# Cross-attention on one core: a new opening, and probabilities turned by VectorE and DRAM instead of TensorE

## The diff under test

The turning of the probabilities: units 0 to 15 stay on TensorE. From unit 16 on VectorE transposes within 32x32 blocks, SyncE stores the result to a scratch in DRAM in four transfers and fetches it back in one with the blocks' places exchanged; GpSimd, not VectorE, takes the remainder of these units. The opening: ScalarE normalises the context (VectorE half of the last tile), gate and mask are loaded behind the weights, the first two pairs of x are loaded during the K products, v_out has two buffers, and the first splits of M are made while M is still being formed. The last addition and store are halved.

```diff
-    PROBS = 12
+    PROBS = 8
+    TURNED = 2
+    BY_KEY = 4
+    Q32 = 32
+    ON_PE = 16
+    p_scr = nc.dram_tensor("p_scratch", [8 * ROUNDS - ON_PE, P, 4, P], F32, kind="Internal").ap()
...
-        v_out = at("v_out", 48, [P, 2, CT, HD], F32R)
+        v_out = [at("v_out0", 32, [P, 2, CT, HD], F32R), at("v_out1", 96, [P, 2, CT, HD], F32R)]
...
-                return (-1, -1, -1, -1, 0, 0, 1, 1, 2, 2, 4, 4, 5, 5)[q]
+                return (-1, -1, -1, -1, -1, -1, 1, 1, 2, 2, 3, 3, 4, 4)[q]
...
-        MAX, EXP, SUM = 0, 2, 4
+        MAX, EXP, SUM, TURN, FETCH, AHEAD = 0, 2, 4, 6, 8, 11
...
@@ sync
-            sp.dma_start(mask_u8[:], mask.partition_broadcast(P)).then_inc(consts_in, 16)
             for w in range(16):
                 load_weight(w)
-            load_x(0)
+            sp.dma_start(gate_s[:], gate.partition_broadcast(P)).then_inc(gate_in, 16)
+            sp.dma_start(mask_u8[:], mask.partition_broadcast(P)).then_inc(mask_in, 16)
...
+                if kind == "K" and half == 0 and c in (5, 7):
+                    load_x((c - 5) // 2)
-                if (kind, half, c) == ("V", 1, 1):
+                if (kind, half, c) == ("V", 1, 0):
                     store_v(0)
...
+            def store_p(u):
+                v = u - ON_PE
+                sp.wait_ge(turned, v + 1)
+                to = p_scr[v].rearrange("(h k) i n -> k h i n", h=4)
+                for i in range(4):
+                    sp.dma_start(to[:, :, i, :], p_turned[v % TURNED][i * Q32:(i + 1) * Q32, :].rearrange(
+                        "k (h n) -> k h n", h=4)).then_inc(p_stored[v % TURNED], 16)
+
+            def fetch_p(u):
+                v = u - ON_PE
...
+                elif v >= BY_KEY:
+                    sp.wait_ge(p_lo_made, u - BY_KEY + 1)
+                sp.wait_ge(p_stored[v % TURNED], 64 * (v // TURNED + 1))
+                sp.dma_start(by_key(u), p_scr[v].rearrange("p i n -> p (i n)")).then_inc(p_in[v % BY_KEY], 16)
...
+                for u in units(soft_slot, z - TURN):
+                    if u >= ON_PE:
+                        store_p(u)
+                for u in units(soft_slot, z - FETCH):
+                    if u >= ON_PE:
+                        fetch_p(u)
...
@@ gpsimd
+            def split_p_lo(u):
+                pool.wait_ge(p_hi_made, u + 1)
...
+                nc.gpsimd.tensor_tensor(p_parts[:, u % 2, 1, :], by_key(u), p_parts[:, u % 2, 0, :].bitcast(F32),
+                                        ALU.subtract).then_inc(p_lo_made, 1)
...
@@ scalar
+            def normalise_context(i):
+                act.wait_ge(neg_mean_made, i + 1)
+                n = D if i < CT - 1 else HD
+                nc.scalar.activation(ctx_n[:, i, 0:n], ctx_n[:, i, 0:n], ACT.Identity, bias=neg_mean[:, i:i + 1],
+                                     scale=rstd[:, i:i + 1]).then_inc(normed if i < CT - 1 else last_normed, 1)
...
             def split_p_hi(u):
-                act.wait_ge(p_transposed, u + 1)
+                wait_by_key(act, u)
...
-                nc.scalar.copy(p_parts[:, u % 2, 0, :], banks[:, 6, :]).then_inc(p_hi_made, 1)
+                nc.scalar.copy(p_parts[:, u % 2, 0, :], by_key(u)).then_inc(p_hi_made, 1)
...
@@ vector
-            def normalise_context(i):
...
+            def turn_blocks(u):
+                v = u - ON_PE
+                dve.wait_ge(probs_done, u + 1)
+                wait(dve, p_stored[v % TURNED], 64 * (v // TURNED))
...
+                nc.vector.transpose(p_turned[v % TURNED][:].rearrange("p (h t k) -> p h t k", h=4, t=4),
+                                    prob(u).rearrange("p (t h k) -> p h t k", h=4, t=4)).then_inc(turned, 1)
...
-            add_out(2 * ROUNDS - 1, P4)
+            for g in range(2):
+                add_last(g)
...
@@ tensor
-                    for u in units(turn_at, 4 * (2 * s + g) + c):
-                        transpose_p(u)
+                    for u in units(values_at, 4 * (2 * s + g) + c + 11):
+                        if u < ON_PE:
+                            transpose_p(u)
```

More of the change, by code:

```diff
@@ L66, in xattn_kernel @@
         b_raw = at("b_raw", 112, [P, 3, HC, HD])
-        a_sum = at("a_sum", 136, [P, 2, HC, 2, P])
-        xq = at("xq", 144, [P, 3, HC, HT])
+        xq = at("xq", 136, [P, 3, HC, HT])
+        a_sum = at("a_sum", 160, [P, 2, HC, 2, P])
         a_ring = at("a_ring", 168, [P, 2, 2, HC, 2, P], F32R)
@@ L73, in xattn_kernel @@
         v_diag = at("v_diag", 120, [P, 2, NC, P], F32R)
-        probs = [at("probs0", 200, [P, 9, HT]), at("probs1", 128, [P, 3, HT])]
+        probs = at("probs", 200, [P, PROBS, HT])
+        p_turned = [at("p_turned0", 216, [P, HT]), at("p_turned1", 128, [P, HT])]
+        p_by_key = at("p_by_key", 130, [P, BY_KEY - 1, HT])
         wo_quarter = at("wo_quarter", 200, [P, 2, 4, QW])
@@ L80, in xattn_kernel @@
         w_raw = [at("w_raw0", 0, [P, 8, HD]), at("w_raw1", 200, [P, 8, HD])]
-        w_ring = at("w_ring", 16, [P, 8, 2, HD], F32R)
-        k_half = [at(f"k_half{h}", 48 + 16 * h, [P, 2, HC, B * S], F32R) for h in range(2)]
-        v_out = at("v_out", 48, [P, 2, CT, HD], F32R)
+        k_half = [at(f"k_half{h}", 32 - 16 * h, [P, 2, HC, B * S], F32R) for h in range(2)]
+        w_ring = at("w_ring", 48, [P, 8, 2, HD], F32R)
+        v_out = [at("v_out0", 32, [P, 2, CT, HD], F32R), at("v_out1", 96, [P, 2, CT, HD], F32R)]
         a_parts = at("a_parts", 80, [P, 2, NC, B * S], F32R)
@@ L108, in xattn_kernel @@
         consts_in = sem("consts_in")
+        gate_in = sem("gate_in")
+        mask_in = sem("mask_in")
         ident_zero = sem("ident_zero")
@@ L117, in xattn_kernel @@
         rstd_made = sem("rstd_made")
+        neg_mean_made = sem("neg_mean_made")
         normed = sem("normed")
+        last_normed = sem("last_normed")
         a_transposed = sem("a_transposed")
@@ L169, in xattn_kernel @@
         p_transposed = sem("p_transposed")
+        turned = sem("turned")
+        p_stored = sems("p_stored", TURNED)
+        p_in = sems("p_in", BY_KEY)
         p_hi_made = sem("p_hi_made")
@@ L330, in soft_slot @@
         def soft_slot(u):
-            return turn_at(u) // 4 - 11
+            return split_slot(u) - AHEAD
         def units(when, now):
@@ L336, in prob, with by_key, wait_by_key @@
         def prob(u):
-            i = u % PROBS
-            return probs[i // 9][:, i % 9, :]
+            return probs[:, u % PROBS, :]
+        def by_key(u):
+            if u < ON_PE:
+                return banks[:, 6, :]
+            i = (u - ON_PE) % BY_KEY
+            return p_by_key[:, i - 1, :] if i else p_by_key0[:]
+        def wait_by_key(eng, u):
+            if u < ON_PE:
+                eng.wait_ge(p_transposed, u + 1)
+            else:
+                eng.wait_ge(p_in[(u - ON_PE) % BY_KEY], 16 * ((u - ON_PE) // BY_KEY + 1))
         block = ctx.enter_context(nc.Block())
@@ L394, in store_v @@
                     sp.dma_start(v_scr[part, :, half * HD:(half + 1) * HD].rearrange("(i p) n -> p i n", p=P),
-                                 v_out[:, part].bitcast(F32)).then_inc(v_stored[half], 16)
+                                 v_out[half][:, part].bitcast(F32)).then_inc(v_stored[half], 16)
             for i in range(CT):
@@ L417, in _ @@
             sp.wait_ge(b22_in[1], 16)
-            load_x(1)
+            load_x(2)
             store_v(1)
-            load_x(2)
             def load_s(u):
@@ L426, in load_s @@
                         sp.wait_ge(wo_split_stored[i], 16 * ((WO_PIECES + 2 - i) // 3))
-                elif u == 9:
-                    sp.wait_ge(b_lo_made, 14 * B)
+                elif u >= PROBS + ON_PE:
+                    sp.wait_ge(turned, u - PROBS - ON_PE + 1)
                 elif u >= PROBS:
@@ L491, in slot @@
                 if g == 0:
+                    for w in wo_pieces(s - 1):
+                        store_wo_split(w)
                     y = 2 * (n + 1)
@@ L537, in slot @@
                         load_v(m // 2 + 1, j // 2)
-                for u in range(UNITS):
-                    if soft_slot(u) - 4 == z:
-                        load_s(u)
+                for u in units(soft_slot, z - TURN):
[4 more added lines that the diff above has]
+                        fetch_p(u)
+                for u in units(soft_slot, z + 3):
+                    load_s(u)
             for z in range(2 * STEPS):
@@ L546, in _ @@
                         load_wo_part(i // 4, i % 4)
-            after_product(2 * ROUNDS - 1, P4)
-            for s in q_stored:
-                sp.wait_ge(s, 16 * 2 * ROUNDS)
+            for g in range(2):
+                n, q = 2 * ROUNDS - 1, TARGET[P4]
+                sp.wait_ge(added, 3 * ROUNDS + 7 * ROUNDS - 1 + g + 1)
+                sp.dma_start(quad_rows(out, n, q)[:, g], c_out[:, q, g]).then_inc(q_stored[q], 16)
+            for q in range(4):
+                sp.wait_ge(q_stored[q], 16 * (2 * ROUNDS + (1 if q == TARGET[P4] else 0)))
         @block.gpsimd
@@ L562, in _ @@
```

(136 more changed lines are left out.)

27 lines of the change are left out of this document (17 added, 10 removed).

## The program it belongs to

```python
# x (8, 1024, 1024), audio_kv (8, 64, 1024), 16 heads of 64, mask all ones; float32
a = layer_norm(audio_kv, gamma, beta)
Q = heads(hidden_states @ Wq.T); K = heads(a @ Wk.T); V = heads(a @ Wv.T)
scores = einsum('bhtd,bhsd->bhts', Q, K) * 64 ** -0.5
attn = softmax(where(mask, scores, -inf))
out = heads_joined(einsum('bhts,bhsd->bhtd', attn, V)) @ Wo.T
return hidden_states + tanh(gate) * out
```

## Where the time went without the edit

| | before |
|---|---|
| median of 3 runs | 1558.48 us |
| profiled execution: time | 1557.27 us |
| profiled execution: span | 1555.5 us |
| TensorE matmul busy | 1525.8 us, 98% |
| VectorE busy | 1125.5 us, 72% |
| ScalarE busy | 887.6 us, 57% |
| GpSimd busy | 355.7 us, 23% |
| mean DMA rate | 186 GB/s |
| chain that ended last | PE 88%, DMA 4%, DVE 3% |

### One profiled run, no edit

One profiled execution on the slowest core, in us unless ns is written; L12 is line 12 of the kernel. 1 busy time (PEld: TensorE's weight loads), 2 busy tenths in 40 slices (PEclk: granted clock), 3 DMA queues, 4 the chain that ended last, 5 costly groups with the idle time before them and its releaser, 6 DMA issues.

```text
span 1555.5 us, 20337 instructions
## 1 busy us (share of the span) xinstructions
PE 1525.8 (98%) x7072; PEld 1241.6 (80%) x7072; DVE 1125.5 (72%) x1347; ACT 887.6 (57%) x1890; POOL 355.7 (23%) x252
## 2 busy tenths in 40 slices
PE   7999899999999999999999999999999999999998
PEld 5666678888888788887888888888888888888887
DVE  6444878787878787879767777767777777777643
ACT  3555545454545455547766666666666666666521
POOL 5343000000000000001233344433344332444320
PEclk9999999999999999999999999999999999999999
DMA  7699765666565656556689344553445534445321
GB/s 252 204 360 392 275 216 201 199 215 214 186 223 191 208 188 211 203 176 194 211 291 289 105 140 139 160 164 110 129 126 159 170 124 125 118 145 167 109 95 68
DMA packets 225077, 289.77 MB, mean 186 GB/s; under 512 B 28240, under 2 KB 112336, under 8 KB 224976
## 3 DMA queue, kind: packets, MB, share of 16 engines
q1 hardware_dynamic: 224976, 288.48, 56.6%
HBM read 168.89 MB, written 116.39 MB: 183 GB/s over the span
## 4 chain that ended last, share of the span: by engine, by line
PE 88%; DMA 4%; DVE 3%; ACT 1%; issue 1%; SPq 1%; POOL 0%; ACTq 0%; DVEq 0%
PE banks L1035 28%; PE banks L1037 27%; PE banks L1036 27%; PE banks L1103 4%; PE banks L1064 3%; DMA wo_split_scratch<-wo_ring 1%; DMA xq<-x_t 1%; DMA m_scratch<-m_stage 1%; DVE parts L882 1%; DMA s_scratch<-c_out 1%; DVE a_ring L876 1%; DMA c_out<-x 0%; ACT probs L737 0%; ACT a_ring L677 0%; DVE b_raw L902 0%
## 5 line engine op out<-in xcount | busy, mean ns | idle before, releaser
L1035 PE MATMUL banks<-parts,a_ring 128*128 128x512 f32 x1792 | 711.5, 397 | 10.4 <-DVE a_ring L876 8.3
L1037 PE MATMUL banks<-parts,a_ring 128*128 128x512 f32 x1792 | 700.2, 391 | 0.0
L1036 PE MATMUL banks<-parts,a_ring 128*128 128x512 f32 x1792 | 698.7, 390 | 0.0
L1035 PEld LDWEIGHTS banks<-parts,a_ring 128*128 128x128 f32 x1792 | 337.1, 188 | 80.0 <-DVE a_ring L876 10.9
L1037 PEld LDWEIGHTS banks<-parts,a_ring 128*128 128x128 f32 x1792 | 336.6, 188 | 72.4
L1036 PEld LDWEIGHTS banks<-parts,a_ring 128*128 128x128 f32 x1792 | 337.5, 188 | 66.6
L965 DVE TENSOR_TENSOR c_out<-banks,c_out 128x1024 f32<-128x1024 f32 x160 | 195.6, 1223 | 148.0 <-PE banks L1037 142.5
L737 ACT ACTIVATE probs<-probs,neg_max 128x64 f32<-128x64 f32 x1024 | 259.0, 341 | 1.7 <-DVE neg_max L970 1.7
L677 ACT CAST a_ring<-a_sum 128x1024 fp32r<-128x1024 f32 x128 | 134.3, 1049 | 202.4 <-PE banks L1037 168.8
L590 POOL TENSOR_TENSOR probs<-probs,row_rec 128x512 f32<-128x512 f32 x128 | 134.4, 1051 | 479.4 <-DVE row_rec L979 479.4
L876 DVE TENSOR_TENSOR a_ring<-a_sum,a_ring 128x1024 fp32r<-128x1024 f32 x128 | 180.4, 1410 | 72.8 <-ACT a_ring L677 72.7
(11 more groups left out here) (70 smaller groups left out, 1350.9 us busy)
## 6 DMA issues: line engine op xcount, KB each, us to landing
xq<-x_t SPq DMA_DIRECT2D x32, 1024.0 KB, 6.7
s_scratch<-c_out SPq DMA_DIRECT2D x64, 512.0 KB, 3.1
probs<-s_scratch SPq DMA_DIRECT2D x128, 256.0 KB, 4.1
c_out<-x SPq DMA_DIRECT2D x64, 512.0 KB, 4.5
out<-c_out SPq DMA_DIRECT2D x64, 512.0 KB, 3.1
b_raw<-m_scratch SPq DMA_DIRECT2D x29, 1024.0 KB, 6.7
m_scratch<-m_stage SPq DMA_DIRECT2D x16, 1792.0 KB, 13.8
wo_split_scratch<-wo_ring SPq DMA_DIRECT2D x56, 256.0 KB, 5.8
```

Of the source, the lines that this page charges most:

```text
L1035: pe.matmul(to, wl, mh, start=first, stop=False, skip_group_check=joined)
L1036: pe.matmul(to, wh, ml, start=False, stop=False, skip_group_check=joined)
L1037: return pe.matmul(to, wh, mh, start=False, stop=last, skip_group_check=joined)
```

## Forecast, written ahead of the run

The prediction took TensorE to bound the kernel, busy 200.00 of 200 us in the second half. Its terms summed as 1558.5 - 55 - 2 - 5 - 1 + 5 = 1500.5 us; it predicted 1500 us, between 1488 and 1530.

## Measured

The kernel now needs 2.7% less time.

The changed kernel takes 1516.04 us (median of 4 runs, 1511.60 to 1520.95) against 1558.26 us: a ratio of 0.9731, 95% interval 0.9711 to 0.9752, 42.2 us faster. The profiled execution took 1520.95 us with a span of 1519.2 us; it is the slowest of the four, so its losses are a little over those of the median.

What follows compares the result with a forecast made beforehand.

Steps and rivals of the forecast that it cites:

- The transposes off TensorE, 55 us: Second half: four transposes a unit leave TensorE for 112 of 128 units, 0.49 us a unit, giving 55 us.
- Allowance for late remainders and for SyncE, 5 us: Turned units: 5 us added for late remainders and for SyncE, which issues five more transfers a unit and waits in order.
- The strongest way to be slower: Turned units: GpSimd's late remainders or SyncE's waits cost 1.2 us a unit, 134 us against 63 gained, about 1629 us.
- The DRAM traffic fits: Round trip of turned units adds some 95 GB/s to 139 GB/s; it fits, as one stretch already has 319 GB/s.
- VectorE some 80%, GpSimd near 60%: Second half: VectorE's work stays level in a period 8% shorter, some 80% busy; GpSimd gains about 1.2 us a unit.
- The opening, 2 us in the first 20 us: First 20 us, TensorE idle 11.3: ScalarE takes most of the normalisation from VectorE, worth 2 us.
- Between 160 and 210 us, 5 us: TensorE idle 6.8 us, clock at 0.91 for 20 us: earlier x loads, second v_out and earlier splits give back 5 us.
- The end, 1 us: End of the kernel: the halved last addition and store give 1 us.

## Looking back

### Why the prediction was nearly right, and which of its terms were not

The prediction was 1500 us, with a range of 1488 to 1530; measured were 1516.0 us. The main cause of the gap is that SyncE stores each unit that VectorE has turned by four transfers: with one in their place the kernel was 19 us faster. The direction held, and so did the gain per transpose that leaves TensorE, once SyncE was relieved. Three terms were mis-sized: the allowance for SyncE, the first 20 us, and the losses that the new opening and loads brought later, which stood at nothing.

**The transposes off TensorE, 55 us: held, but the changed kernel did not get them all.** With the opening and the end alone changed and every unit still transposed on TensorE, the kernel took 1552.4 us, 4.7 us less than before the change. With the turned units and SyncE relieved of three of its four stores a unit, it took 1496.0 us (runs of 2 KB) and 1497.7 us (512 bytes), each 61.1 us less than the time of before taken beside it. The difference is 56.4 us, with TensorE busy 200.00 of 200 us. TensorE was the limit, and what left it came back one for one. The changed kernel has 42.2 us in all.

**Allowance for late remainders and for SyncE, 5 us: the step that failed.** It is 19 us, for the four stores a unit. One store in place of four gave 18.9 us, with 2 KB runs and with 512-byte runs alike; four stores with 2 KB runs kept nearly all the loss (1513.1 us). The prediction named SyncE, "which issues five more transfers a unit and waits in order", but did not price it. The price could be estimated from the trace of before, where an issue took 0.4 to 0.5 us: four stores and a fetch are about 2.3 us in a unit of 5.4 us, on top of the loads and stores already there. From 850 to 1400 us issuing took 28% of SyncE's time before and 73% after. Such a stream is not full, but little is left in it to catch up after an ordered wait: the changed kernel's SyncE stood 5.8 us over two loads of c_out, the second behind a store that it had itself issued late. A unit then took 10.0 us from the end of its turn to the issue of its fetch, against the 5.4 planned, and ScalarE waited 178.4 us in all for fetched probabilities. Behind that wait in ScalarE's order stands the copy of the attention output out of the bank that TensorE's next values product needs: 13.2 of the 17.9 us by which TensorE's matmuls were late from 850 to 1400 us ended within 0.14 us of such a copy, and 4.6 us at a late a_ring remainder of VectorE.

The Trainium skill, "DMA: Bandwidth & Descriptors", Rules for kernel authors, says of spreading transfers over several issuing engines that "it only saves sequencer issue time". Here issue time was what was short, and the DMA engines were not: with one short-run store a DMA share of 0.81, against 0.80 in the changed kernel, went with a TensorE that never waited in the stretch. Whether issuing the stores from another engine would have given the same was not tried.

**The strongest way to be slower, 1.2 us a unit by GpSimd's remainders or SyncE's waits: the second half of it came, at a seventh of that size.** 18.9 us over 112 units are 0.17 us a unit. GpSimd's remainder of the probabilities was ready 1.1 us or more before each values product that waited.

**More distance was no cure.** Prepared two half-steps earlier, the units hardly waited for the fetch (6.3 us), and the kernel took 1509.3 us, 7 us less and not 19: VectorE's waits for scores grew from 42.4 to 61.3 us and it waited 9.7 us for c_out, both of which come through the same stream.

**"The DRAM traffic fits": held.** 139 GB/s and some 95 were added up to 234; 235 were measured. That they agree so closely is in part luck: the 139 were not scaled up for the shorter period, and the changed kernel did not reach that period. With one store a unit, where it was reached, the rate was 249 GB/s, and it fitted too.

**VectorE some 80%, GpSimd near 60%: held.** The block transpose took 0.70 us against 0.67 estimated; VectorE was at 79%, GpSimd at 64%. With one store VectorE was at 76%. The remainder on GpSimd took 1.46 us on average and not 1.2. The feared delay from it was not the cause: with one store and the same remainders on GpSimd TensorE never waited in the stretch, and with the remainders back on VectorE the kernel was 7 us slower (1523.1 us).

**The opening, 2 us in the first 20 us: measured 0.** ScalarE takes the normalisation, but its queue also has the casts of the first weights between the tiles. It waited 0.74 us for the load of the first of them, and had no gap from 9.94 us on, with three casts of 0.6 us among its normalisations, each of which took 1.24 us for a whole tile, against 0.81 us on VectorE before. The chain of the kernel after goes through it:

```profile
3.65 6.27 DMA w_raw<-wk_t
9.94 0.62 ACT w_ring L677
10.56 1.15 ACT ctx_n L682
11.75 3.59 PE banks L1163 x18
15.34 1.52 DVE a_scaled_t L893 x2
```

The scaled context began at 15.3 us in this execution and in the one before. One in-order queue was exchanged for another.

**Between 160 and 210 us, 5 us: it was more, about 7 us, and then given back in part.** The granted clock stayed at 1.00 where it had been 0.91, and the idle time went from 6.8 to 1.6 us. By the end of the opening the profiled execution was 8.7 us ahead, of which 1.6 us had come by 130 us. But about 2 us went again near 290 us and about 3 near 725 us, also in the kernel without turned units, so that all of the new opening and end was worth 4.7 us (1552.4 against 1557.1) and not 8. The second loss can be followed in the trace: the scores of a unit are now loaded three half-steps ahead instead of four. One such load was issued right behind 1 MB of x, and the loads of v_diag followed; it landed only at 720.59:

```profile
709.29 0.51 SPq L397 DMA_DIRECT2D xq<-x_t  x1
709.84 0.86 SPq L462 DMA_DIRECT2D probs<-s_scratch  x1
713.53 11.14 SPq L489 DMA_DIRECT2D v_diag<-v_scratch  x16
```

```profile
720.61 0.69 DVE L1061 TENSOR_REDUCE neg_max<-probs 128x8 f32<-128x512 f32 x1 [3.44 <-DMA probs<-s_scratch]
721.22 1.22 DVE L955 TENSOR_TENSOR a_ring<-a_sum,a_ring 128x1024 fp32r<-128x1024 f32 x1
```

VectorE's maximum stood 3.44 us for it, its later work was late by that, and TensorE lost 3.2 us at 731.59 before a_ring. In the kernel before, the same unit's scores were issued before that load of x and landed 4.0 us before their maximum began. That the later load is the cause was not tried by itself; the loss near 290 us, beside two 1 MB loads of x and a slow store of the Wo parts, was not traced further, and it did not fall at the same place in every execution.

**The end, 1 us: 1.3 us** in the two profiled executions.

**Sum.** 1558.3 less 4.7 for opening and end, less 56.4 for the transposes, plus 18.9 for SyncE's stores is 1516.1 us. The parts are differences of the same runs, so that they close on the measured 1516.0 is no proof of its own.

### What to carry to other kernels

Price the issuing engine as you price any other: count its transfers in a period, take an issue's time from the trace, and add the ordered waits, for an engine that issues 73% of the time can already be the one that runs late. When data goes through DRAM to be rearranged, put the pieces into one transfer before lengthening its runs or starting it earlier; here the number of transfers was worth 19 us, the run length nothing with one store and 3 to 5 us with four, and more distance 7. Whether one transfer can also put the pieces in their places, as the kernel needs it, was not shown here. When work is moved from one in-order engine to another, read what already stands in the new engine's order at that place.

### What the runs showed of the hardware

VectorE and GpSimd do hold one another up, and these rows look like a whole block rather than a share. In the kernel after, a remainder that usually takes 1.22 us takes 2.9 when a 2.4 us sum of GpSimd has begun before it; rows of VectorE and of GpSimd:

```profile
1068.68 2.90 DVE L955 TENSOR_TENSOR a_ring<-xq,a_ring 128x1024 fp32r<-128x1024 f32 x1 [2.03 <-ACT a_ring L735]
```

```profile
1068.11 2.40 POOL L638 TENSOR_TENSOR a_sum<-xq 128x1024 f32<-128x1024 f32 x1
```

GpSimd ends at 1070.51 and VectorE 1.07 us later. At 1158.40 the same pair gives 2.92 us for the remainder, which ends 1.08 us after GpSimd's sum. The Trainium skill, "SBUF — State Buffer", SBUF: two separate sides, calls the shared pair of ports "an exclusive lock, not a bandwidth split", held for the whole instruction, between a GpSimd operation that reads SBUF and a VectorE one with two SBUF inputs; these rows agree. It cost nothing where TensorE had slack ahead: with one store a unit the a_ring remainders still averaged 1331 ns (a_sum) and 1260 ns (xq), above their median of 1225 ns, and TensorE never waited in the stretch.

Four stores of 64 KB took SyncE 0.45 us each, one store of 256 KB 0.33 us with 2 KB runs and 0.36 us with 512-byte runs: an issue's cost hardly followed its size.
